# Gates in one group, dense products in pairs, two-bank vector operations in a fused cross-attention and gated-linear-attention kernel

## Chip, cores and metric

The kernel runs on one core of a Trainium2 chip. The metric is the device time of one execution in microseconds (us), as the median of several runs. The engines are named as in the profile: PE (matmul), PEld (its weight loads), DVE (vector), ACT (scalar), POOL (GpSimd), SP (which issues most DMAs).

## What is computed

The input x is 8 x 1024 rows of 512. Two blocks are applied one after the other, each with a residual. The reference, cut to what matters here (chunks of 64 rows, H = 8 heads of 64):

```
h   = einsum(rmsnorm(layernorm(x)) , W_in) + b_in ; x1 = x + depool(h, ctx)     # block 1
xn  = layernorm(x1)
q1, k1, v = xn@Wq*scale, xn@Wk, xn@Wv
q2, k2    = xn@Wqa@Wqb*scale, softmax(xn@Wka@Wkb per head)
gk1, gk2  = log_sigmoid(xn@Wg1a@Wg1b + bg1)/16, log_sigmoid(xn@Wg2a@Wg2b + bg2)/16
e = softmax(xn@We) ; one expert of 4 per row (top 1), its weight scales q2 and k2
o = gla(q1, k1, v, gk1) + sum over experts of gla(q_e, k_e, v, gk_e)             # S_t = diag(exp(gk_t)) S + k_t^T v_t
g = xn@Wga@Wgb
o = o * rsqrt(mean(o*o per head) + eps) * norm_w * (g * sigmoid(g))
out = x1 + o@Wo
```

## The kernel before

The 8192 rows are worked in 64 tiles of 128 rows. Each engine has an instruction list of its own, written by hand, and `step(i, u)` is one round of it. In round i the engines work on three tiles at once: tile a = i is in block 1, tile b = i - 1 in the projections and gates of block 2, tile c = i - 2 in attention, state and output. Rounds 4 to 63 are a loop of two rounds per pass. The order on an engine is that of the code; engines wait for each other on semaphores (`at(engine, semaphore, tile)`), and an engine that waits holds up everything behind it on its list.

PSUM has 8 banks of 128 x 512 f32, `bank[0]` to `bank[7]`, reused many times in a round.

The PE's round, in order: scores of tile c for the routed branch (`attention(k2_t, q2_t)`), the low-rank product of tile b (`low`, 12 matmuls with 260 columns), the transposes of tile a's x, the scores of the dense branch (`attention(k1_t, q1_t)`), q1 (12 matmuls of 512 columns, each a product of split fp32r parts: `times`), the output gate `z` (`up(1, ((2, 0, LORA),))`, 3 matmuls with 64 rows of weights), the dense state products of the even heads (`dense(0)`), then k1 in four parts (`keys_and_own`), each followed by two products of scores with v (`own`), and between them the q2/k2 up-projection (`up(0, ...)`, 6 matmuls with 64 rows, into two banks) and the two decay gates (`up(1, ((0, 64, GLR + 1), (1, 96, GLR + 1)))`, 6 matmuls with 17 rows, into two banks). Then `dense(1)`, the routed state products (`routed`, two halves), the two cumulative gate sums (`cum_mat`, semaphores gt1_made and gt2_made), v with four small blocks of decay products between its parts, the depool, state updates, W_in, five groups of transposes and the output product with `wo_s`.

The gates are made as log-sigmoid by steps of one bank: DVE writes min(-z, 40) to SBUF, ACT takes Exp and Ln (of 1 + x), DVE takes max(-z, that). For the output gate ACT makes the sigmoid from it with one more Exp, DVE multiplies by norm_w (`g_norm`) and POOL multiplies the two (`g_silu`). The head outputs are summed over experts by DVE from PSUM, 16 operations of 128 x 128 in each round (L1181, L1183), then the base (L1189).

The PE matmul operands of the row tiles: K = 64 matmuls lie at rows 0 or 64 of the array, the decay gates' K = 17 matmuls at rows 64 and 96.

Of the kernel before, what the change touches and what calls it, by code (L numbers as in the profile page):

```python
# [26 lines left out]
P = 128  # L27
# [13 lines left out]
WEIGHTS = 2 + 3 * KC  # L41
SELECTED = 12
SMALL = 5 + 5 + 5 + 2
# [3 lines left out]
def xattn_ffn(nc, x, ctx_in, lens, w_in, b_in, g_res, g_init, wq, wk, wv, wqa, wqb, wka, wkb,  # L47
# [14 lines left out]
    with stack:  # L62
# [3 lines left out]
        def sem(name):  # L66
            return stack.enter_context(nc.semaphore(name))

        bank = [stack.enter_context(nc.psum_tensor(f"bank{i}", [P, D], F32)) for i in range(8)]
# [26 lines left out]
        norm_s = sb("norm_s", [P, DK])  # L96
# [58 lines left out]
        gate_l = sb("gate_l", [P, 3, D])  # L155
        g_norm = sb("g_norm", [P, D])
        sig = gate_l[:, 2, :]
        g_silu = sb("g_silu", [P, D])
# [4 lines left out]
        k2_fac = sb("k2_fac", [P, H])  # L163
# [38 lines left out]
        w_stage = [[g_norm, q2, q1, k1], [x1, e1p, e1m, e2p], [o, resid, q1_t[:, :, :].rearrange("p a t -> p (a t)"), k2_exp]]  # L202
# [14 lines left out]
                  gate_l[:, :, :].bitcast(BF16).rearrange("p a n -> p (a n)")[:, 0:LC * P]]  # L217
# [9 lines left out]
            low_made low_out low_turned low_copied l_max_made l_read l_sub_made l_best_made onehot_made l_exp_made fac_made facq_made  # L227
            q1_made k1_made v_made q1_copied k1_copied v_copied
            k2_made q2_copied k2_maxed k2_subbed k2_exped k2_summed k2_reced k2_faced
            g_normed sig_made silu_made  # L230
# [4 lines left out]
            a1_made a2_made a1e_masked a1o_masked a2e_masked a2o_masked state_first o_even_made o_base_made o_half_made o_made o_sum o_sq_made kv0_made kv1_made kvd_made kv0_added kv1_added  # L235
# [3 lines left out]


        z_made = {j: sem(f"z_made{j}") for j in (1, 2)}
        z_min = [sem(f"z_min{j}") for j in range(3)]
        z_exp = [sem(f"z_exp{j}") for j in range(3)]
        z_ln = [sem(f"z_ln{j}") for j in range(3)]
        l_made = [sem(f"l_made{j}") for j in range(3)]
# [48 lines left out]
        def _(sp):  # L294
# [6 lines left out]
            for dst, src in ((w_in_rows, w_in), (wo_s, wo)):  # L301
                sp.dma_start(dst[:, :, :], src.rearrange("(c p) n -> p c n", p=P)).then_inc(s["weights_in"], 16)
# [42 lines left out]
        def _(pool):  # L345
# [9 lines left out]
            g.memset(half_z[:, :], -1.0 / NORMALIZER)  # L355
# [21 lines left out]
            def then(ins):  # L377
# [14 lines left out]
                            fill=1.0 / NORMALIZER, base=0, pattern=[[1, P]], channel_multiplier=-1))  # L392

            then(g.affine_select(out=cum_mat[64:P, :], in_=cum_mat[64:P, :], compare_op=ALU.is_gt,
                            fill=-1.0 / NORMALIZER, base=64, pattern=[[-1, P]], channel_multiplier=1))
# [11 lines left out]
            def step(i, u):  # L407
# [22 lines left out]
                if live(c):  # L430

                    at(pool, s["sig_made"], c)
                    at(pool, s["g_normed"], c)
                    at(pool, s["o_gated_made"], c - 1)
                    g.tensor_tensor(g_silu[:, :], g_norm[:, :], sig, ALU.mult).then_inc(s["silu_made"], 1)
# [6 lines left out]
                if live(c):  # L442
                    at(pool, s["o_sq_made"], c)
                    at(pool, s["silu_made"], c)
                    g.tensor_tensor(o[:, :], o[:, :], g_silu[:, :], ALU.mult).then_inc(s["o_gated_made"], 1)  # L445
                    at(pool, s["o_var_made"], c)
                    g.tensor_tensor(o_rs[:, :], o_var[:, :], minus_half[:, :], ALU.pow).then_inc(s["o_rs_made"], 1)  # L447
# [31 lines left out]
        def _(act):  # L479
# [7 lines left out]
            sc.dma_start(norm_s[:, :], norm_w.unsqueeze(0).to_broadcast([P, DK])).then_inc(s["small_in"], 16)  # L487
# [6 lines left out]
            for r0, h, src in ((0, 0, wqb), (64, 0, wkb), (0, 1, wgb), (64, 1, wg1b), (96, 1, wg2b)):  # L494
                sc.dma_start(w_up_rows[r0:r0 + src.shape[0], h, :], src).then_inc(s["small_in"], 16)
            for r0, src in ((64 + GLR, bg1), (96 + GLR, bg2)):
                sc.dma_start(w_up_rows[r0:r0 + 1, 1, :], src.unsqueeze(0)).then_inc(s["small_in"], 16)
# [13 lines left out]
            def step(i, u):  # L511
                a, b, c = i, i - 1, i - 2
                pa, pb, pc = u, 1 - u, u
                if live(a):

                    moved(act, ctx_loaded, a, pa)
                    at(act, s["ctx_var"], a - 1)
                    at(act, s["o_turned"], a - 3)
                    sc.activation(ctx_bin, ctx[:, pa, :], ACT.Square, accum_out=ctx_ss[:, :]).then_inc(s["ctx_sq"], 1)
                if live(b):  # L520
# [4 lines left out]
                if live(b):  # L525
                    at(act, s["low_turned"], b)
                    at(act, z_made[1], b - 1)
# [4 lines left out]
                if live(a):  # L532
                    at(act, s["xhat_turned"], a)
                    at(act, s["w_made"], a - 1)
                    sc.copy(xhat_hi[:, :, :], bank[0][:, :].rearrange("p (c t) -> p c t", c=KC)).then_inc(s["xhat_t_made"], 1)
# [5 lines left out]
                if live(b):  # L541
# [4 lines left out]
                    at(act, z_min[2], b)  # L546
                    sc.activation(gate_l[:, 2, :], gate_l[:, 2, :], ACT.Exp).then_inc(z_exp[2], 1)
                    at(act, z_exp[2], b)
                    sc.activation(gate_l[:, 2, :], gate_l[:, 2, :], ACT.Ln, bias=1.0).then_inc(z_ln[2], 1)
# [4 lines left out]
                    at(act, s["k1_made"], b)  # L554
                    at(act, s["kt1_made"], b - 1)
                    sc.mul(k1[:, :], bank[3][:, :], rs2[:, pb:pb + 1]).then_inc(s["k1_copied"], 1)
                    at(act, z_min[0], b)
                    sc.activation(gate_l[:, 0, :], gate_l[:, 0, :], ACT.Exp).then_inc(z_exp[0], 1)
                    at(act, z_exp[0], b)
                    sc.activation(gate_l[:, 0, :], gate_l[:, 0, :], ACT.Ln, bias=1.0).then_inc(z_ln[0], 1)  # L560
                    at(act, z_min[1], b)
                    sc.activation(gate_l[:, 1, :], gate_l[:, 1, :], ACT.Exp).then_inc(z_exp[1], 1)
                    at(act, z_exp[1], b)
                    sc.activation(gate_l[:, 1, :], gate_l[:, 1, :], ACT.Ln, bias=1.0).then_inc(z_ln[1], 1)
# [3 lines left out]
                    at(act, l_made[2], b)  # L568
                    at(act, s["silu_made"], b - 1)
                    sc.activation(sig, gate_l[:, 2, :], ACT.Exp, scale=-1.0).then_inc(s["sig_made"], 1)  # L570
                if live(b):
# [27 lines left out]

# [11 lines left out]
                if live(c):  # L611
                    at(act, s["o_turned"], c)
                    at(act, s["y_made"], c - 1)
                    sc.copy(o_t[:, :, :], bank[6][:, :].rearrange("p (c t) -> p c t", c=KC)).then_inc(s["o_t_made"], 1)  # L614
                if live(b):
# [6 lines left out]
                if live(b):  # L622
                    at(act, s["q2_turned"], b)
                    sc.copy(q2_t[:, :, :], bank[5][:, :].rearrange("p (a t) -> p a t", a=PAIRS)).then_inc(s["q2_t_made"], 1)
                if live(b):
# [13 lines left out]
        def _(pe):  # L639
# [62 lines left out]
            def step(i, u):  # L702
                a, b, c = i, i - 1, i - 2
                pa, pb, pc = u, 1 - u, u
                def attention(kt, qt, first):

                    for pr in range(PAIRS):
                        for j in range(2):
                            last = mm(bank[5 + j][:, pr * P:(pr + 1) * P], kt[rows(j), pr, :], qt[rows(j), pr, :],  # L709
                                      start=first and pr == 0, stop=not first, skip_group_check=True)  # L710
                    return last

# [12 lines left out]
                if live(a):  # L725
                    moved(pe, x_in, a, pa)
                    at(pe, s["k2_t_made"], a - 2)
                    turn(0, xs[:, pa]).then_inc(s["xhat_turned"], 1)

                    at(pe, s["tri_made"], a)  # L730
                    at(pe, s["xn_lo_made"], a - 1)
                    mm(bank[1][:, 0:P], ones_b[:, :], tri_bound[:, :], start=True, stop=True).then_inc(s["cum_made"], 1)
                if live(c):
                    at(pe, s["q1_t_made"], c)
                    at(pe, s["k1_t_made"], c)
                    at(pe, s["a2o_masked"], c)
# [7 lines left out]
                if live(b):  # L744
# [4 lines left out]
                def head_cols(pr, j):  # L749
                    return slice((2 * pr + j) * DK, (2 * pr + j + 1) * DK)  # L750

                def dense(j):

                    for pr in range(PAIRS):
                        last = mm(bank[4][:, head_cols(pr, j)], q1_t[rows(j), pr, :], state[rows(j), pr, 0, :],  # L755
                                  start=(j == 0 and pr == 0), stop=(j == 1), skip_group_check=True)
                    return last

                def own(pr, j):

                    mm(bank[4][:, head_cols(pr, j)], att1[:, j, pr, :], v[:, pc, head_cols(pr, j)],  # L761
                       start=False, stop=(j == 0), skip_group_check=True)

                def routed(half, banks):

                    for pr in (2 * half, 2 * half + 1):
                        for j in range(2):
                            last = mm(bank[banks[j]][:, (pr % 2) * NE * DK:(pr % 2 + 1) * NE * DK], q2_t[rows(j), pr, :],  # L768
                                      state[rows(j), pr, 1:SLOTS, :], start=True, stop=True)
# [522 lines left out]
```

## Time and profile before

| | us |
|---|---|
| median of 3 runs (lowest, highest) | 2835.14 (2834.14, 2835.2) |
| profiled execution: device time / span | 2835.34 / 2833.6 |
| busy PE | 2672.2 (94% of the span) |
| busy PEld | 1844.1 (65%) |
| busy DVE | 2035.6 (72%) |
| busy ACT | 1264.2 (45%) |
| busy POOL | 1116.8 (39%) |
| granted TensorE clock, mean | 0.992 of full speed |

Busy time of an engine is the sum of its instructions' spans. Matmuls are pipelined, so a busy PE is not a PE at its peak: what a matmul costs is read from the distance between the starts of two neighbours, as the chain of waits shows it. A time in brackets behind a timeline row is idle time of that engine before the row, and what ended it.

### The profile page before, as it was taken

To read this page: it belongs to the slowest core of one execution; us is meant where nothing else is said; L and a number is where in the kernel's file an instruction comes from. 1 tells how busy PE (TensorE), PEld (TensorE's weight loads), DVE (VectorE), ACT (ScalarE), POOL (GpSimd) and SP (SyncE) were. 2 spreads that over 40 slices of the span, in tenths; PEclk is the share of its full clock that TensorE was granted. 3 is DMA by queue.
4 is the path that set the end of the run, shared out by engine and by line. 5 is a ranking of instruction groups with operands and counts; after the bars stand their busy time and mean duration, and the time that the engine had idled before them with its cause. 6 is when DMAs were issued, how large, how long until landed. Compare 5 with 4: busy or idle time off the path is not lost.

```text
span 2833.6 us, 49152 instructions
## 1 busy us (share of the span) xinstructions
PE 2672.2 (94%) x16303; PEld 1844.1 (65%) x16303; DVE 2035.6 (72%) x5023; ACT 1264.2 (45%) x2576; POOL 1116.8 (39%) x869
## 2 busy tenths in 40 slices
PE   3799999999999999999999999999999999999997
PEld 2566666666666666666666666666666666666665
DVE  6577777677777677677677677677677677677675
ACT  1344444444444444444444444444444444444442
POOL 1233443443443443443443443443443443443442
PEclk9899999999999999999999999999999999999998
DMA  4000000000000000000000000000000000000000
GB/s 118 23 16 31 30 15 30 30 15 30 30 15 30 30 15 30 30 15 30 30 15 30 30 15 30 30 15 30 30 15 30 30 15 30 30 15 30 30 4 12
DMA packets 35101, 74.22 MB, mean 26 GB/s; under 512 B 7362, under 2 KB 7458, under 8 KB 35076
## 3 DMA queue, kind: packets, MB, share of 16 engines
q1 hardware_dynamic: 30640, 72.42, 7.5%
q10 hardware_dynamic: 4436, 1.49, 0.3%
q8 instruction: 13, 0.21, 0.0%
q14 instruction: 12, 0.10, 0.0%
HBM read 57.11 MB, written 16.78 MB: 26 GB/s over the span
## 4 chain that ended last, share of the span: by engine, by line
PE 74%; DVE 14%; ACT 6%; issue 6%; DVEq 0%; POOL 0%; SPq 0%; DMA 0%; POOLq 0%
PE bank L698 12%; PE bank L700 8%; PE bank L699 8%; PE bank L692 8%; PE bank L686 7%; PE bank L777 6%; PE bank L874 4%; DVE o L1183 3%; PE bank L761 3%; PE bank L709 3%; PE bank L864 2%; DVE bank L1054 2%; PE bank L893 2%; PE bank L863 2%; PE bank L853 2%
## 5 line engine op out<-in xcount | busy, mean ns | idle before, releaser
L445 POOL TENSOR_TENSOR o<-o,g_silu 128x512 f32<-128x512 f32 x64 | 81.6, 1275 | 1154.8 <-ACT o_n L585 1154.8
L1183 DVE SCALAR_TENSOR_TENSOR o<-bank,onehot_late,o 128x128 f32<-128x128 f32 x768 | 234.1, 346 | 13.5
L692 PE MATMUL bank<-wo_s,o_t 128*128 128x512 f32 x512 | 232.9, 598 | 0.3 <-ACT o_t L614 0.3
L597 ACT ACTIVATE v_e<-bank,onehot_rs 128x512 f32<-128x512 f32 x256 | 155.1, 690 | 45.7 <-PE bank L874 45.7
L761 PEld LDWEIGHTS bank<-v,att 128*128 128x128 f32 x1024 | 152.8, 190 | 23.2 <-DVE att L1083 0.7
L709 PE MATMUL bank<-q_t,k_t 64*128 64x128 f32 x2048 | 148.7, 284 | 19.5 <-DVE bank L1054 19.1
L768 PE MATMUL bank<-state,q_t 64*128 64x256 f32 x1024 | 166.6, 397 | 0.0
L1229 DVE TENSOR_TENSOR state<-state,bank 128x256 f32<-128x256 f32 x64 | 27.0, 422 | 189.1 <-PE bank L893 189.1
L1261 DVE TENSOR_TENSOR x_late<-bank,x_late 128x512 f32<-128x512 f32 x64 | 44.3, 692 | 160.3 <-PE bank L692 160.3
L447 POOL TENSOR_TENSOR o_rs<-o_var,minus_half 128x8 f32<-128x8 f32 x64 | 105.3, 1645 | 132.6 <-DVE o_var L1212 132.5
L709 PEld LDWEIGHTS bank<-q_t,k_t 64*128 64x128 f32 x2048 | 126.1, 187 | 43.5 <-issue 42.7
L692 PEld LDWEIGHTS bank<-wo_s,o_t 128*128 128x128 f32 x512 | 93.2, 192 | 93.9 <-issue 93.4
L471 POOL TENSOR_TENSOR state<-state,dec 128x1280 f32<-128x1280 f32 x64 | 149.8, 2340 | 3.9 <-DVE state L1229 3.9
L421 POOL TENSOR_TENSOR state<-state,dec_first 128x1280 f32<-128x1280 f32 x64 | 149.2, 2332 | 0.3
L698 PE MATMUL bank<-wv_hi,xn_hi 128*128 128x512 f32 x256 | 124.2, 485 | 25.3 <-DVE o L1183 25.3
L768 PEld LDWEIGHTS bank<-state,q_t 64*128 64x128 f32 x1024 | 110.9, 186 | 52.4 <-issue 47.8
L761 PE MATMUL bank<-v,att 128*128 128x64 f32 x1024 | 141.2, 261 | 0.6 <-DVE att L1083 0.6
L1161 DVE SCALAR_TENSOR_TENSOR gate_l<-bank,gate_l 128x512 f32<-128x512 f32 x192 | 131.5, 685 | 12.0 <-ACT gate_l L560 12.0
L1154 DVE TENSOR_SCALAR gate_l<-bank 128x512 f32<-128x512 f32 x128 | 82.5, 687 | 73.7 <-PE bank L777 73.7
L755 PEld LDWEIGHTS bank<-state,q_t 64*128 64x128 f32 x1024 | 128.2, 187 | 10.8
L755 PE MATMUL bank<-state,q_t 64*128 64x64 f32 x1024 | 134.3, 271 | 0.0
L416 POOL TENSOR_TENSOR rs_a<-var_a,minus_half 128x2 f32<-128x2 f32 x64 | 45.2, 706 | 224.0 <-DVE var_a L1047 224.0
(335 smaller groups left out, 7685.7 us busy)
## 6 DMA issues: line engine op xcount, KB each, us to landing
ctx<-in_ctx SPq DMA_DIRECT2D x64, 512.0 KB, 3.6
xs<-in_x SPq DMA_DIRECT2D x64, 256.0 KB, 3.6
out<-x_late SPq DMA_DIRECT2D x64, 256.0 KB, 2.0
ctx<-in_L_xattn_W_in SPq DMA_DIRECT2D x1, 1024.0 KB, 8.0
wo_s<-in_L_ffn_Wo SPq DMA_DIRECT2D x1, 1024.0 KB, 9.8
q<-in_L_ffn_Wq SPq DMA_DIRECT2D x2, 256.0 KB, 9.8
b_in_s<-in_L_xattn_b_in ACTq DMA_DIRECT2D x1, 256.0 KB
g_init_s<-in_L_xattn_g_init ACTq DMA_DIRECT2D x1, 256.0 KB
```

Source lines behind the costliest of these rows:

```text
L597: last = sc.mul(v_e[:, e, :], bank[3][:, :], onehot_rs[:, e:e + 1])
L686: last = te.transpose(bank[bk][:, k * P:(k + 1) * P], src[:, k * P:(k + 1) * P], ident[:, :])
L692: last = mm(bank[bk][:, :], lhs_t[:, k, :], w[:, k, :], start=(k == 0), stop=(k == KC - 1))
L698: mm(dst, x_hi[:, k, :], w_hi[:, k, :], start=(k == 0), stop=False)
L699: mm(dst, x_hi[:, k, :], w_lo[:, k, :], start=False, stop=False)
L700: return mm(dst, x_lo[:, k, :], w_hi[:, k, :], start=False, stop=(k == KC - 1))
L709: last = mm(bank[5 + j][:, pr * P:(pr + 1) * P], kt[rows(j), pr, :], qt[rows(j), pr, :], start=first and pr == 0, stop=not first, skip_gro ...
L755: last = mm(bank[4][:, head_cols(pr, j)], q1_t[rows(j), pr, :], state[rows(j), pr, 0, :], start=(j == 0 and pr == 0), stop=(j == 1), skip_ ...
L761: mm(bank[4][:, head_cols(pr, j)], att1[:, j, pr, :], v[:, pc, head_cols(pr, j)], start=False, stop=(j == 0), skip_group_check=True)
L768: last = mm(bank[banks[j]][:, (pr % 2) * NE * DK:(pr % 2 + 1) * NE * DK], q2_t[rows(j), pr, :], state[rows(j), pr, 1:SLOTS, :], start=True ...
L777: last = mm(bank[bk][:, :], x_part[at_row:at_row + height, half * P:(half + 1) * P], w_part[at_row:at_row + height, half, :], start=(n == ...
L1183: last = ve.scalar_tensor_tensor(part, one, onehot_late[:, pc, e:e + 1], part, ALU.mult, ALU.add)
```

## The change

- **Gates.** The output gate and both decay gates are made by one group of 9 matmuls (`up(1, three parts)`): three row tiles (rows 0 to 63, 64 to 80, 96 to 112) into three banks, for each of the three split products. They follow q1 directly.
- **Log-sigmoid.** For both decay gates at once, over two banks: ACT Abs from PSUM, Exp(-x), Ln(1 + x); DVE takes min(z, 0) minus that in one operation. Signs of `half_z` and `cum_mat` are turned. The sigmoid of the output gate has a chain of its own on ACT (Exp, Ln, Exp) behind a DVE operation `g_neg`, and DVE multiplies it with z (`silu_made`); POOL's product and `g_norm` are gone, and norm_w is multiplied into `wo_s` once, at the start.
- **Dense state products.** `dense()` issues even and odd heads alternately, into two banks (`pair_o`), all behind `own`.
- **Banks.** The 8 banks become four pairs; DVE masks, expert sums, the base sum and the gates work on two banks with one operation. The expert sums are 8 operations of 128 x 256 in place of 16 of 128 x 128.
- **Order.** On the PE the x transposes go to another bank; v is one run of 12 matmuls and its decay products go behind the state updates in the W_in loop; the x1 transposes stand between the halves of the output product; PE waits for `silu_made` before the second half of `own`, since the odd heads' bank holds z until then. On DVE the statistics of x stand behind the router's row maximum, and the xn_lo split stands ahead of the residual sum. k2's factor is folded into one operation.

On the PE, behind q1 (`w_up` are the up-projection weights, `onehot` the expert choice, `att` the masked scores); before:

```order
L777 MATMUL bank<-w_up_hi,up_hi 128x512 [waits low_copied]
L777 MATMUL bank<-w_up_lo,up_hi 128x512
L777 MATMUL bank<-w_up_hi,up_lo 128x512
L755 MATMUL bank<-state,q_t 128x64 [waits state_first]
L755 MATMUL bank<-state,q_t 128x64 x3
L805 MATMUL bank<-ident,onehot 4x128 [waits dist_made,onehot_made]
```

and of the change, with the wait for the output gate further down:

```order
L730 MATMUL pair_o<-w_up_hi,up_hi 128x512 [waits low_copied]
L730 MATMUL pair_z<-w_up_hi,up_hi 128x512 x2
L730 MATMUL pair_o<-w_up_lo,up_hi 128x512
L730 MATMUL pair_z<-w_up_lo,up_hi 128x512 x2
L730 MATMUL pair_o<-w_up_hi,up_lo 128x512
L730 MATMUL pair_z<-w_up_hi,up_lo 128x512 x2
L686 MATMUL pair_r<-wk_hi,xn_hi 128x512 [waits dist_made]
...
L707 MATMUL pair_o<-v,att 128x64 [waits res_made,silu_made]
L707 MATMUL pair_o<-v,att 128x64
L730 MATMUL pair_a<-w_up_hi,up_hi 128x512 [waits same_used]
```

The decay gates have joined the first group, the dense products have left this place, and a wait for `silu_made` stands ahead of the third part of `own` and of the q2/k2 up-projection.

On DVE, behind the masked scores (`decay_w` and `in_past` are tile a's depool weights), before:

```order
L1103 TENSOR_TENSOR xhat_lo<-bank,xhat_hi 128x512 [waits xhat_t_made]
L1108 TENSOR_SCALAR decay_w<-dist 128x128 [waits dep_made,dist_made]
L1111 TENSOR_SCALAR in_past<-dist,rs_a 128x128 [waits a_rs,dep_w_made]
...
L1125 TENSOR_SCALAR gate_l<-bank 128x512 [waits silu_made,z_made2]
L1131 TENSOR_TENSOR mask<-bank,triu 128x128 [waits gt2_made,a2o_masked,same_made]
```

and of the change, up to the operation that raises `silu_made` (`sig` is the output gate's sigmoid, L1122 the last factor):

```order
L1080 TENSOR_SCALAR onehot<-l_rank,l_best 128x4 [waits hot_turned,v_copied,l_best_made]
L1084 TENSOR_TENSOR xhat_lo<-pair_o,xhat_hi 128x512 [waits xhat_t_made]
L1089 TENSOR_SCALAR decay_w<-dist 128x128 [waits dep_made,dist_made]
L1092 TENSOR_SCALAR in_past<-dist,rs_a 128x128 [waits a_rs,dep_w_made]
L1097 TENSOR_SCALAR sig<-pair_o 128x512 [waits silu_made,z_made]
...
L1122 TENSOR_TENSOR g_silu<-pair_o,sig 128x512 [waits o_gated_made,sig_made]
L1127 TENSOR_TENSOR mask<-pair_a,triu 128x128 [waits gt2_made,a2_masked,same_made]
```

The gate's product has moved from POOL to DVE, where the depool weights of tile a stand ahead of it, and the PE now waits for it.

The core of the diff:

```diff
-                if live(b):
-                    at(pe, s["low_copied"], b)
-                    up(1, ((2, 0, LORA),)).then_inc(z_made[2], 1)
-                if live(c):
-                    at(pe, s["state_first"], c)
-                    dense(0).then_inc(s["o_even_made"], 1)
...
+                    at(pe, s["low_copied"], b)
+                    up(1, ((2, 0, LORA), (0, 64, GLR + 1), (1, 96, GLR + 1))).then_inc(s["z_made"], 1)
+                    at(pe, s["dist_made"], b + 1)
+                    keys(0)
...
+                    keys(3).then_inc(s["k1_made"], 1)
+                    at(pe, s["silu_made"], b)
+                if live(c):
+                    at(pe, s["res_made"], c - 1)
+                    own(0, 1)
+                    own(1, 1)
+                if live(b):
+                    at(pe, s["same_used"], b)
+                    up(0, ((6, 0, LORA), (5, LORA, LORA))).then_inc(s["k2_made"], 1)
+                if live(c):
+                    own(2, 1)
+                    own(3, 1)
                     at(pe, s["state_first"], c)
+                    dense().then_inc(s["o_base_made"], 1)
...
+                def dense():
+                    for pr in range(PAIRS):
+                        for j in range(2):
+                            last = mm(pair_o[:, j, pr * DK:(pr + 1) * DK], q1_t[rows(j), pr, :], state[rows(j), pr, 0, :],
+                                      start=False, stop=True, skip_group_check=True)
+                    return last
...
                     for k in range(KC):
                         last = times(bank[3][:, :], xn_hi, xn_lo, wv_hi, wv_lo, k)
-                        mm(bank[2][:, 2 * k:2 * k + 2], gate_l[:, 0, k * P:(k + 1) * P], half_z[:, :],
-                           start=True, stop=True)
...
# ACT
                     sc.mul(q1[:, :], bank[7][:, :], rs2[:, pb:pb + 1]).then_inc(s["q1_copied"], 1)
+                    at(act, s["z_made"], b)
+                    at(act, s["dec_made"], b - 1)
+                    sc.activation(gate_l[:, :, :], pair_z[:, :, :], ACT.Abs).then_inc(s["z_abs"], 1)
+                    at(act, s["g_neg"], b)
+                    sc.activation(sig[:, :], sig[:, :], ACT.Exp).then_inc(s["g_exp"], 1)
+                    at(act, s["g_exp"], b)
+                    sc.activation(sig[:, :], sig[:, :], ACT.Ln, bias=1.0).then_inc(s["g_ln"], 1)
+                    at(act, s["g_ln"], b)
+                    sc.activation(sig[:, :], sig[:, :], ACT.Exp, scale=-1.0).then_inc(s["sig_made"], 1)
+                    at(act, s["z_abs"], b)
+                    sc.activation(gate_l[:, :, :], gate_l[:, :, :], ACT.Exp, scale=-1.0).then_inc(s["z_exp"], 1)
+                    at(act, s["z_exp"], b)
+                    sc.activation(gate_l[:, :, :], gate_l[:, :, :], ACT.Ln, bias=1.0).then_inc(s["z_ln"], 1)
...
# DVE
+                    ve.tensor_tensor(both, both, over_both(mask2[:, pc, :]), ALU.mult).then_inc(s["a2_masked"], 1)
...
+                    at(dve, s["z_made"], b)
+                    at(dve, s["silu_made"], b - 1)
+                    ve.tensor_scalar(sig[:, :], bank[2][:, :], -1.0, 87.0, ALU.mult, ALU.min).then_inc(s["g_neg"], 1)
...
+                    at(dve, s["sig_made"], b)
+                    at(dve, s["o_gated_made"], b - 2)
+                    ve.tensor_tensor(g_silu[:, pb, :], bank[2][:, :], sig[:, :], ALU.mult).then_inc(s["silu_made"], 1)
...
+                    at(dve, s["z_ln"], b)
+                    ve.scalar_tensor_tensor(gate_l[:, :, :], pair_z[:, :, :], 0.0, gate_l[:, :, :], ALU.min,
+                                            ALU.subtract).then_inc(s["l_made"], 1)
...
+            then(ve.tensor_scalar(wo_s[:, :, :], wo_s[:, :, :], norm_col[:, 0:1], None, ALU.mult))
```

## Rows read from the trace of the kernel before

**Rows 1.** Timeline of PE, one round: start, length, instruction, [idle before it].

```profile
1402.04 1.16 PE L709 MATMUL bank<-q_t,k_t 64*128 64x128 f32 x16
1403.51 0.39 PE L698 MATMUL bank<-low_hi,xn_hi 128*128 128x260 f32 x1 [0.31 <-DVE xn_lo L1265]
...
1406.01 1.16 PE L709 MATMUL bank<-q_t,k_t 64*128 64x128 f32 x16 [0.30 <-DVE bank L1054]
...
1421.32 1.13 PE L831 MATMUL bank<-gate_l,cum_mat 128*128 128x512 f32 x2 [0.34 <-DVE gate_l L1161]
...
1424.97 0.50 PE L698 MATMUL bank<-wv_hi,xn_hi 128*128 128x512 f32 x1 [0.40 <-DVE o L1183]
...
1444.54 1.16 PE L709 MATMUL bank<-q_t,k_t 64*128 64x128 f32 x16
```

**Rows 2.** Chain of waits in the same round: start, time on the chain, work.

```profile
1407.54 0.23 PE bank L698
...
1410.33 0.90 PE bank L777 x3
1411.23 0.84 PE bank L755 x8
1412.07 0.20 PE bank L805
...
1412.97 0.39 PE bank L761 x4
1413.36 0.29 PE bank L698
...
1416.84 0.90 PE bank L777 x6
1417.74 0.43 PE bank L698
...
1425.93 0.12 PE bank L851 x2
1426.05 0.23 PE bank L853 x2
1426.28 0.33 PE bank L698
```

**Rows 3.** Timeline of POOL, the same round.

```profile
1404.70 0.71 POOL L416 TENSOR_TENSOR rs_a<-var_a,minus_half 128x2 f32<-128x2 f32 x1 [2.45 <-DVE var_a L1047]
1405.37 2.33 POOL L421 TENSOR_TENSOR state<-state,dec_first 128x1280 f32<-128x1280 f32 x1
1407.66 1.29 POOL L429 TENSOR_TENSOR xs<-xs,b_in_s 128x512 f32<-128x512 f32 x1
...
1410.15 0.62 POOL L441 COPY x_late<-x 128x512 f32<-128x512 f32 x1
1428.83 1.27 POOL L445 TENSOR_TENSOR o<-o,g_silu 128x512 f32<-128x512 f32 x1 [18.07 <-ACT o_n L585]
```

**Rows 4.** Timeline of DVE, one operation in two rounds.

```profile
112.90 0.23 DVE L1197 TENSOR_SCALAR k_fac<-k_rec,fac 128x8 f32<-128x8 f32 x1
...
1428.96 1.18 DVE L1197 TENSOR_SCALAR k_fac<-k_rec,fac 128x8 f32<-128x8 f32 x1
```

**Rows 5.** Timeline of ACT, the same round.

```profile
1402.70 1.06 ACT L519 ACTIVATE o_n<-ctx 128x1024 bf16<-128x1024 f32 x1
...
1412.00 0.31 ACT L538 ACTIVATE decay_w<-decay_w 128x128 f32<-128x128 f32 x1 [3.40 <-DVE decay_w L1108]
...
1413.34 0.63 ACT L547 ACTIVATE gate_l<-gate_l 128x512 f32<-128x512 f32 x1
```

**Rows 6.** Stretches near the start: length, busy time of each engine, PEclk (granted clock).

```profile
92.00:96.00 4.00, 1.75 (x10) 0.99 (x8) 2.59 (x7) 1.41 (x2) 0.56 (x1) 1.00 0.26 75
...
108.00:110.00 2.00, 0.21 (x1) 0.00 (x0) 1.93 (x4) 1.72 (x3) 0.00 (x0) 1.00 0.00 0
...
112.00:114.00 2.00, 1.93 (x4) 0.89 (x4) 1.72 (x5) 1.31 (x3) 0.61 (x1) 0.56 0.00 0
```

More of the change, by code:

```diff
@@ L748, in step @@
                     last.then_inc(s["q1_made"], 1)
[L749 to L769, printed above, removed]
-                    return last
-                def up(half, parts):
-                    for n, (x_part, w_part) in enumerate(((up_hi, w_up_hi), (up_hi, w_up_lo), (up_lo, w_up_hi))):
-                        for bk, at_row, height in parts:
-                            last = mm(bank[bk][:, :], x_part[at_row:at_row + height, half * P:(half + 1) * P],
-                                      w_part[at_row:at_row + height, half, :], start=(n == 0), stop=(n == 2))
-                    return last
+                    at(pe, s["low_copied"], b)
@@ new lines, in step @@
+                    up(1, ((2, 0, LORA), (0, 64, GLR + 1), (1, 96, GLR + 1))).then_inc(s["z_made"], 1)
+                    at(pe, s["dist_made"], b + 1)
+                    keys(0)
+                    at(pe, s["onehot_made"], b)
+                    at(pe, s["a1_masked"], b - 1)
+                    te.transpose(bank[6][0:NE, 0:P], onehot[:, :], ident[:, :]).then_inc(s["hot_turned"], 1)
+                    keys(1)
+                if live(c):
+                    at(pe, s["a1_masked"], c)
+                    at(pe, s["xhat_lo_made"], c + 2)
+                    own(0, 0)
+                    own(1, 0)
@@ L870, in step @@
                             at(pe, s["dep_copied"], c + 2)
-                        for n, pr in enumerate(prs):
+                        for which, pr in enumerate(prs):
                             for j in range(2):
                                 hd = slice((2 * pr + j) * DK, (2 * pr + j + 1) * DK)
-                                last = mm(bank[bk][rows(j), n * NE * DK:(n + 1) * NE * DK], kt2[:, hd],
+                                last = mm(bank[bk][rows(j), which * NE * DK:(which + 1) * NE * DK], kt2[:, hd],
                                           v_e[:, :, hd], start=True, stop=True)
@@ L915, in step @@
                     at(pe, s["dec_exped"], c + 1)
-                    product(2, o_t, wo_s).then_inc(s["y_made"], 1)
+                    for k in range(2):
+                        mm(bank[2][:, :], o_t[:, k, :], wo_s[:, k, :], start=(k == 0), stop=False)
                 if live(a):
@@ L920, in step @@
                     turn(1, x1).then_inc(s["xn_turned"], 1)
+                if live(c):
+                    for k in range(2, KC):
+                        last = mm(bank[2][:, :], o_t[:, k, :], wo_s[:, k, :], start=False, stop=(k == KC - 1))
+                    last.then_inc(s["y_made"], 1)
             run(pe, step)
```

367 lines of the change are left out of this document (161 added, 206 removed).

## The prediction, made before the changed kernel ran

> **What bounds the kernel now.** I read the timeline of PE first, to get one round and the gaps in it, then the chain of waits, since only the distance between starts says what a matmul costs. One round is 1402.04 to 1444.54, 42.5 us [rows 1], and 64 of them make most of the 2833.6 us. The PE waits in four places only: 0.31 for xn_lo, 0.30 for the masked scores, 0.34 for the first decay gate, 0.40 for the expert sums [rows 1]. Everything else in the round is issue time of the PE, so the PE's list is the bound and the other engines count only where they reach those waits. The sum below is made for one round and then taken 64 times, against the profiled execution (2835.34; the median 2835.14 lies 0.2 lower). Under about 0.2% (6 us) this kernel's runs do not tell a difference from none.
>
> **Taken off the PE.** (a) The output gate's three matmuls take 0.90 on the chain, and the six of the two decay gates, in two row tiles, take the same 0.90 [rows 2]: two row tiles side by side cost what one does. If a third tile does so too, the new group of nine costs 0.90, so **0.90 less**. (b) The dense state products cost 0.84 for eight passes of one row tile [rows 2], and twice that in a round (`dense(0)`, `dense(1)`). No row shows them paired. Nearest is the score product, same weights (64 x 128) and twice the columns, alternately on both row tiles: 16 passes in 1.16 [rows 1]. So the 16 paired passes cost 1.16 at most, and 0.84 at least, if they pair perfectly. The first is the nearer row, less the slower first load: 1.1, **0.55 less**. (c) An fp32r matmul of 512 columns costs 0.23 in a run, but the first behind other work more: 0.29 behind `own`, 0.43 behind a row-tile group [rows 2]. With one group fewer among the k1 parts **0.1** goes.
>
> **Moved on the PE.** v loses its four blocks of decay products (0.12 + 0.23 each) and three slower first matmuls (0.33 for 0.23): 1.7. The same blocks come back in the W_in loop behind column-tiled state products, where a block has a slower first load ahead of it as well: 0.35 to 0.45 each, 1.4 to 1.8. **Nothing** net. Splitting the output product by the x1 transposes keeps its issue time.
>
> **The four old waits.** xn_lo: ACT and DVE need 1.4 after the x1 transposes, and now half an output product (1.7) and a score product (1.16) lie between; gone, but the first load of `low` is then seen, 0.2 net. Masked scores: the statistics of x no longer stand ahead of the mask on DVE, while `low` and the x transposes cover it; 0.4 with the issue gap around it. First decay gate and expert sums: the new wait below gives ACT and DVE time for both. Counted from its end (14.4 into the round, below), PE has 0.8 of `own`, 0.9 of q2/k2, 1.1 of dense and 1.15 of routed products before the first cumulative sum, 18.3; ACT has two two-bank operations (1.06 each, from 13.7) and DVE one (1.2), 17.0: 1.3 early. The expert sums of the first half, four operations of 0.5, run from 18.3 to 20.4; v stands behind three more PE groups of 1.06, at 21.5: 1 us early. Gone: 0.34 and 0.40. Together **1.35 less**. So far 2.9 less.
>
> **The wait that is added.** PE stops ahead of the third part of `own` until `silu_made`; behind it stand the q2/k2 gate, the dense and routed products, both cumulative sums and v, so all of it slips. When does each side arrive? I count from the start of the round, 1402.04.
>
> PE: the output gate ended 9.19 into the round (1411.23) [rows 2]; with the two early waits gone 8.6, decay gates included. From there to the wait lie k1's four parts, the expert transpose, the small same-expert product and two parts of `own`: before, the stretch from the transpose to the last k1 part (1412.07 to 1417.74) is 5.67 and holds two groups of 0.90 and three of `own` (0.39) [rows 2]; less 1.80 and 0.39, plus the last part (0.75), plus a slower first part (0.2) and less one elsewhere (0.14), 4.3. PE arrives at **12.9**.
>
> The gate: ACT must first do decay, carry and the q1 copy of this round, 1.34 from the first's start to the next work (1412.00 to 1413.34) [rows 5]; then Abs over two banks (1.06 for 1024 elements), Exp, Ln, Exp at 0.63 and 0.04 for each hand-over [rows 5], then DVE's product, about 0.7: 4.9 from the start of decay. Decay waits for DVE's `dist_pos` (L1108 before). If DVE runs freely, that is done at 8.4, and the gate at 8.4 + 4.9 = 13.4: a wait of 0.6.
>
> But DVE will not run freely. The same small operation, SBUF to SBUF, took 0.23 us in a round where POOL was idle and 1.18 in a steady one [rows 4], and it ends at 1430.14, where POOL's product of 1428.83 to 1430.10 ends [rows 3]: such a DVE operation waits for POOL's to finish. POOL runs four operations in a row, 0.67, 2.3, 1.3 and 0.6 [rows 3], from the moment that it gets the variances. Before, that was 2.7 into the round; now the statistics stand behind the row maximum, which needs `low` (ends 2.8): 1.1 for the maximum and 1.1 for the statistics, 5.0. So POOL is busy from 5.0 to 9.9, just where `onehot`, `dist_pos` and `in_past` stand, three operations of that kind. The state product ends at 8.0 and frees `onehot`; xhat_lo reads PSUM and runs; `dist_pos` is held by POOL's sum until 9.3. Decay starts at 9.4, the gate is there at 9.4 + 4.9 = **14.3 to 14.4**: PE waits **1.5**.
>
> **The sum.** 0.90 + 0.55 + 0.10 + 1.35 - 1.5 = 1.4 less in a round of 42.5. 64 rounds: 90 us. The prologue gains one DVE operation over `wo_s` (2048 elements, 1.4 us) on its chain. 2835 - 90 + 1 = **2745 us**. The other added work is hidden: five more DMAs, beside a DVE chain that holds the prologue's first 38 us; the two-bank masks and sums, since DVE's whole round gets shorter. With pairing perfect and the gate 0.3 early or late, this case lies between 2720 and 2770.
>
> **Rivals.** (1) **The gate comes in time**: POOL does not hold `dist_pos` (its variances come sooner, or that form is not held). For: the long free stretches of POOL. Against: the two lengths of one operation [rows 4]. The wait falls to 0.6 or 0.8, 2.1 less in a round: 2700. (2) **The three tiles do not run side by side.** One has 64 rows and two 17, and no row of before shows such sizes together, only 64 with 64 and 17 with 17. Then the 0.90 is not saved, and each of five changes of size may cost the 0.1 to 0.2 that a first load costs behind another kind of work (0.33 or 0.43 for 0.23) [rows 2]: 2.3 to 2.8 for the group in place of 0.90. The PE then arrives at 14.3 to 14.8, the gate at 14.4 as before, because ACT's queue and not z holds it: most of the loss comes out of the wait. 1.0 to 1.4 less in a round, 2745 to 2772; I put it at 2760. The Trainium skill's page "TensorEngine Tiling (Array Packing)", Key Properties, states that changing the tiling mode, and not just the tile, drains the TensorE; 64 and 32 rows are two modes there, so by that page this rival holds, and the group saves nothing by itself. No trace here shows it yet. (3) **The clock falls** (the slower side). Near the start, after a stretch with the PE busy 0.21 of 2 us, the granted clock fell from 2.4 to 1.2 GHz, 0.56 over a stretch of 2 us [rows 6] and about as long in the next: 0.9 us lost twice, some 1.7 us. If the new wait does that in each round, 1.4 less becomes 0.3 more: 2855. Against it: a stretch of 4 us with the PE busy 1.75 kept the full clock [rows 6], and a wait of 1.5 leaves more than that. [...]
>
> **Chances.** Forecast 0.55, rival 1 0.17, rival 2 (where it lies apart from the forecast) 0.14, rival 3 0.04; 0.10 for other waits that eat half of the gain (o_n or the decay products late), 2790. Faster holds in all but rival 3 and a part of the last: 0.93; within 0.2%: 0.02; slower 0.05. Range: from rival 1 with perfect pairing (2690) to the half gain (2795).
>
> **What would show it.** In the profile of the changed kernel: nine gate matmuls in about 0.9 on the chain, or in 2.3 and more; an idle time of 1 to 2 us of PE ahead of the `own` matmul, released by DVE's g_silu; `dist_pos` (L1089) with 0.6 us or more, ending where POOL's sum into xs ends; the eight dense instructions in 1.1; no idle PE ahead of `low`, the cumulative sums and v; a round of 41.1. The prediction is wrong if the PE waits elsewhere as long (o_n transposes, output product), if the decay blocks cost more than 0.5 each, or if the clock shows under 0.99.

## The result, and the profile of the changed kernel

The changed kernel takes **2737.24 us** (median of 4 runs, 2734.5 to 2740.46) against 2834.69 before: a ratio of 0.9657, with a 95% interval of 0.964 to 0.9673. Predicted were 2745 (2690 to 2795). The profiled execution took 2739.75 us with a span of 2737.4 and a granted clock of 0.99.

Timeline of PE in the changed kernel, one round (start, length, instruction):

```profile
1398.71 1.16 PE L701 MATMUL pair_a<-q_t,k_t 64*128 64x128 f32 x16
...
1406.19 0.49 PE L730 MATMUL pair_o<-w_up_hi,up_hi 64*128 64x512 f32 x1
1406.62 0.50 PE L730 MATMUL pair_z<-w_up_hi,up_hi 17*128 17x512 f32 x2
...
1408.76 0.50 PE L686 MATMUL pair_r<-wk_hi,xn_hi 128*128 128x512 f32 x1
...
1412.79 0.40 PE L688 MATMUL pair_r<-wk_hi,xn_lo 128*128 128x512 f32 x1
1413.25 0.66 PE L707 MATMUL pair_o<-v,att 128*128 128x64 f32 x4
...
1439.64 1.16 PE L701 MATMUL pair_a<-q_t,k_t 64*128 64x128 f32 x16
```

The round is 1398.71 to 1439.64, **40.93 us** (42.5 before [rows 1], 41.1 predicted). The lengths of PE overlap; distances between starts count. The gate group shows two things. The two decay gates still go side by side (x2 in one step), but the output gate, 64 rows, does not join them: there are six steps, 0.43 apart, and the key product follows at 1408.76. From its first start to that of the key product the group takes **2.57 us**, where the prediction had 0.90 and the two old groups 0.90 each [rows 2].

Chain of waits of the same kernel, the same round (start, time on the chain, work):

```profile
1407.54 0.71 DVE decay_w L1089
...
1409.03 0.69 ACT q L538
1409.71 0.91 ACT gate_l L542
...
1412.51 0.70 DVE g_silu L1122
...
1413.25 0.66 PE pair_o L707 x4
...
1415.40 1.04 PE pair_o L714 x16
1416.44 0.92 PE pair_r L722 x8
...
1420.53 0.23 PE pair_r L686
...
1423.33 0.86 PE pair_a L836 x2
...
1427.12 0.43 PE pair_r L686
...
1434.04 0.49 PE pair_r L674 x4
...
1435.84 1.72 PE pair_o L893 x4
```

Ahead of the third `own` product the chain leaves PE and runs over DVE's `dist_pos` (written decay_w here), ACT's queue and g_silu. The gate is there at 1413.25, 14.54 into the round; predicted were 14.3 to 14.4. PE itself gets there at 1413.02 (the last key matmul starts at 1412.79 and a step is 0.23), so it waits 0.23, not 1.5. The sixteen dense products take 1.04 (predicted 1.1; 2 x 0.84 before [rows 2]). v, twelve matmuls, takes 2.80 (1420.53 to 1423.33), the W_in loop with the decay blocks 6.92.

DVE and POOL in the changed kernel, the same stretch, from the timeline of all engines:

```profile
1404.59 2.33 POOL L417 TENSOR_TENSOR state<-state,dec_first 128x1280 f32<-128x1280 f32 x1
...
1406.08 0.87 DVE L1080 TENSOR_SCALAR onehot<-l_rank,l_best 128x4 f32<-128x4 f32 x1
...
1406.89 1.27 POOL L425 TENSOR_TENSOR xs<-xs,b_in_s 128x512 f32<-128x512 f32 x1
...
1407.47 0.77 DVE L1089 TENSOR_SCALAR decay_w<-dist 128x128 f32<-128x128 f32 x1
1408.10 0.61 POOL L431 COPY x_late<-x 128x512 f32<-128x512 f32 x1
1408.16 0.63 DVE L1092 TENSOR_SCALAR in_past<-dist,rs_a 128x128 f32<-128x128 f32 x1
```

`onehot` ends at 1406.95, with POOL's state product (1406.92); `dist_pos` at 1408.24, with the sum into xs (1408.16); `in_past` at 1408.79, with the copy (1408.71). The three are held as forecast, each until 0.03 to 0.08 after the end of POOL's operation. The Trainium skill's page "SBUF — State Buffer", section "SBUF: two separate sides", states that VectorE and GpSimd share a port pair under an exclusive lock, which the loser waits out for the whole instruction; the trace agrees, 0.77 here against 0.21 for the same `dist_pos` where POOL is idle (experiment 2).

### The profile page after: what moved, and what is told of

Its sections match the earlier page's. It is cut to its first block, busy times and chain, and to the rows that moved or that the text cites. A ratio compares the mean times of both kernels' runs of the same rounds, so it can differ in the third digit from the quotient of the medians.

```text
span 2737.4 us, 48035 instructions
## 1 busy us (share of the span) xinstructions
PE 2659.9 (97%) x16303; PEld 1773.8 (65%) x16303; DVE 1956.2 (71%) x4064; ACT 1313.9 (48%) x2512; POOL 1074.0 (39%) x805
## 4 chain that ended last, share of the span: by engine, by line
PE 74%; ACT 10%; DVE 9%; issue 6%; DVEq 0%; POOL 0%; SPq 0%; DMA 0%; ACTq 0%; POOLq 0%
PE pair_r L686 5%; PE pair_a L701 5%; PE pair_r L687 4%; PE pair_r L688 4%; PE pair_a L847 4%; PE pair_o L893 4%; PE pair_o L900 4%; PE pair_o L707 3%; PE pair_o L869 3%; PE pair_a L837 2%; PE pair_o L714 2%; PE pair_z L819 2%; PE pair_z L813 2%; PE pair_o L864 2%; PE pair_a L722 2%
## 5 line engine op out<-in xcount | busy, mean ns | idle before, releaser
L707 PEld LDWEIGHTS pair_o<-v,att 128*128 128x128 f32 x1024 | 140.0, 192 | 67.2 <-DVE g_silu L1122 32.3
L588 ACT ACTIVATE v_e<-pair_r,onehot_rs 128x512 f32<-128x512 f32 x256 | 155.0, 689 | 45.5 <-PE pair_a L847 45.5
L707 PE MATMUL pair_o<-v,att 128*128 128x64 f32 x1024 | 162.9, 283 | 6.6 <-DVE att L1068 1.4
L701 PEld LDWEIGHTS pair_a<-q_t,k_t 64*128 64x128 f32 x2048 | 124.3, 187 | 59.9 <-issue 59.1
L701 PE MATMUL pair_a<-q_t,k_t 64*128 64x128 f32 x2048 | 148.7, 285 | 1.9 <-DVE pair_a L1025 1.4
L847 PE MATMUL pair_a<-v_e,kt 128*64 128x256 f32 x1024 | 125.9, 388 | 3.3 <-DVE o L1165 3.3
L686 PE MATMUL pair_r<-wv_hi,xn_hi 128*128 128x512 f32 x256 | 127.1, 496 | 0.0
L686 PE MATMUL pair_r<-w_in_hi,xhat_hi 128*128 128x512 f32 x256 | 124.8, 487 | 0.0
L686 PE MATMUL pair_r<-wk_hi,xn_hi 128*128 128x512 f32 x256 | 123.7, 483 | 0.0
L1122 DVE TENSOR_TENSOR g_silu<-pair_o,sig 128x512 f32<-128x512 f32 x64 | 44.3, 692 | 111.1 <-ACT sig L548 111.1
L893 PE MATMUL pair_o<-wo_s,o_t 128*128 128x512 f32 x256 | 121.6, 598 | 0.4 <-ACT o_t L593 0.4
L900 PE MATMUL pair_o<-wo_s,o_t 128*128 128x512 f32 x256 | 120.5, 593 | 0.0
```

The lines of the kernel that those rows point to most:

```text
L588: last = sc.mul(v_e[:, e, :], bank[3][:, :], onehot_rs[:, e:e + 1])
L686: mm(dst, x_hi[:, k, :], w_hi[:, k, :], start=(k == 0), stop=False)
L701: last = mm(pair_a[:, j, pr * P:(pr + 1) * P], kt[rows(j), pr, :], qt[rows(j), pr, :], start=first and pr == 0, stop=not first, skip_group ...
L707: mm(pair_o[:, j, pr * DK:(pr + 1) * DK], att1[:, j, pr, :], v[:, pc, head_cols(pr, j)], start=(pr == 0), stop=False, skip_group_check=True)
L847: last = mm(bank[bk][rows(j), which * NE * DK:(which + 1) * NE * DK], kt2[:, hd], v_e[:, :, hd], start=True, stop=True)
L893: mm(bank[2][:, :], o_t[:, k, :], wo_s[:, k, :], start=(k == 0), stop=False)
```

## The experiments

Six kernels' times stand against 2833.86 or 2833.88 us of the kernel before on the same chip; experiment 4 is a single run, so its time has no interval. Line numbers of edited kernels differ by a few.

**1. The gates apart.** Theory: the group's 2.57 is in the shade of the gate's wait. Rival: it costs what it takes.

```diff
-    up(1, ((2, 0, LORA), (0, 64, GLR + 1), (1, 96, GLR + 1))).then_inc(s["z_made"], 1)
+    up(1, ((2, 0, LORA),))
+    up(1, ((0, 64, GLR + 1), (1, 96, GLR + 1))).then_inc(s["z_made"], 1)
```

> The changed kernel with the gate group put back into two: first the output gate's three matmuls, then the decay gates' six, still behind q1. In the changed kernel the group of nine takes 2.57 us on PE (1406.19 to 1408.76), six steps of 0.43 with no overlap of the 64-row and the 17-row tiles. Theory A (the way over DVE, held by POOL, and ACT to silu_made sets when PE goes on; the group lies in the shade of that wait): the group falls to about 1.8, the idle time of PE ahead of the third part of own grows from 0.2 to about 1.0 us, and the time stays within 8 us of the changed kernel's 2737. Rival B (the length of the gate group sets the round): 0.77 us less in each of 64 rounds, 2688. Rival C (tiles overlap in the group of nine too, and the trace only draws them apart): the group gets longer and the time rises by up to 40 us.

Measured: 2736.77 us (2735.52 to 2737.57), ratio 0.9658 [0.9642, 0.9674], the time of the changed kernel. Timeline of PE in this kernel:

```profile
1397.21 1.16 PE L701 MATMUL pair_a<-q_t,k_t 64*128 64x128 f32 x16
...
1404.69 0.50 PE L730 MATMUL pair_o<-w_up_hi,up_hi 64*128 64x512 f32 x1
1405.03 0.39 PE L730 MATMUL pair_o<-w_up_lo,up_hi 64*128 64x512 f32 x1
...
1405.57 0.50 PE L730 MATMUL pair_z<-w_up_hi,up_hi 17*128 17x512 f32 x2
...
1406.47 0.51 PE L686 MATMUL pair_r<-wk_hi,xn_hi 128*128 128x512 f32 x1
...
1411.77 0.66 PE L707 MATMUL pair_o<-v,att 128*128 128x64 f32 x4 [0.88 <-DVE g_silu L1123]
```

Apart, the same nine matmuls take 1.78 (1404.69 to 1406.47): a step within one shape takes 0.23, or 0.34 if it is the first one behind a change, and the step at the change takes 0.31, so a change of shape costs about 0.2 in all. The 0.8 saved comes back whole, as 0.88 of idle PE ahead of the `own` product, which starts 14.56 into the round (1397.21 to 1411.77), against 14.54 in the changed kernel. So theory A holds: the gate sets the round, and the group is in its shade. Rival B's 2688 falls with the time, rival C with the shorter group.

**2. POOL's order.** The product of the state with its first decay is moved ahead of the square roots, so that it no longer lies beside `onehot` and `dist_pos`. Theory: the hold moves the gate. Rivals: the gate group alone sets the round, or those operations are slow for another reason than POOL. In short form:

```diff
+    state *= dec_first            # with its two waits
     rs_a = var_a ** -0.5
-    state *= dec_first            # with its two waits
```

> The changed kernel with two operations of POOL swapped: the state's first product (2.33 us) goes ahead of the power that makes rs_a, so that it runs at the start of the round and not while DVE makes onehot, dist_pos and in_past. Theory A: DVE's onehot and dist_pos lose most of their 0.87 and 0.77 us, dist_pos ends about 0.9 us sooner, g_silu is done at about 13.7 us into the round in place of 14.5; PE then arrives last because of its gate group, so only its wait of 0.2 us goes: 10 to 15 us less, 2722 to 2728. Rival B (the gate group alone): no change beyond 4 us. Rival D (those DVE operations are slow for another reason than POOL): their lengths and the time stay.

Measured: 2740.62 us (2740.26 to 2741.3), ratio 0.9672 [0.9656, 0.9688], no gain. Timeline of DVE in this kernel:

```profile
1406.09 0.38 DVE L1080 TENSOR_SCALAR onehot<-l_rank,l_best 128x4 f32<-128x4 f32 x1
...
1406.99 0.21 DVE L1089 TENSOR_SCALAR decay_w<-dist 128x128 f32<-128x128 f32 x1
...
1411.78 0.69 DVE L1122 TENSOR_TENSOR g_silu<-pair_o,sig 128x512 f32<-128x512 f32 x1 [0.99 <-ACT sig L548]
```

The hold is mostly gone: 0.38 and 0.21 instead of 0.87 and 0.77 (`onehot` still ends with POOL's copy, at 1406.45), so rival D falls. The gate is done at 1412.47, 13.75 into a round that starts at 1398.72, and PE, which comes at 14.31, does not wait for it. The round is 40.58, 0.35 shorter, worth 22 us; yet the time did not fall. Rival B had that number, but not its reason, since the round did get shorter. The granted clock tells where the gain went: 0.979 over the run, against 0.99. Windows of this kernel: one gate group and the stretch behind it, and the same a round earlier (length, busy us of PE, PEld, DVE, ACT, POOL, then PEclk):

```profile
299.50:302.10 2.60, 2.60 (x10) 1.10 (x9) 1.27 (x5) 1.40 (x3) 0.32 (x1) 1.00 0.00 0
302.10:305.40 3.30, 3.30 (x12) 2.51 (x11) 2.25 (x9) 3.12 (x5) 0.00 (x0) 0.53 0.00 0
...
258.90:261.50 2.60, 2.60 (x10) 1.10 (x9) 1.24 (x5) 1.40 (x3) 0.30 (x1) 1.00 0.00 0
261.50:264.90 3.40, 3.40 (x20) 2.53 (x19) 2.26 (x9) 3.21 (x5) 0.00 (x0) 1.00 0.00 0
```

Right behind the group the clock drops from 2.4 to 1.2 GHz and the key product runs at half speed, with no gap of PE ahead of it; a round earlier, behind the same group, it does not. Between 138 and 2682 us the profile holds sixteen such drops, one in every fourth or fifth round. The round with this one is 42.15 (score product to score product, 292.05 to 334.20), the round before it 40.58 (251.47 to 292.05): 1.6 each, 25 us together if all cost the same. That accounts for the missing 22.

**3. Both edits.**

> Both edits together: gate group in two and the state's first product first on POOL. Theory A, two paths of equal length that meet at the wait for silu_made: only both together bring the gain, about 0.9 to 1.0 us in a round, 2672 to 2682, more than the sum of the two alone. Rival B: 2688, as with the first edit alone. If the waits behind (decay gates, expert sums) now end last, 2690 to 2710 and an idle PE ahead of the cumulative gate sums or of v.

Measured: 2670.25 us (2666.91 to 2671.7), ratio 0.9425 [0.9409, 0.9441], a round of 39.92 (1401.79 to 1441.71) and a clock of 0.992, with no drop inside the loop. Theory A holds, 2 us below its range. Either edit alone gave nothing, together they give 67 us: freeing the gate (2) makes the group's length count, shortening the group (1) makes PE arrive earlier, and the drops do not come. About 22 of the 67 us were already in experiment 2's shorter round and went to the drops there. In this kernel the key matmul ahead of the wait starts at 1415.07 and `own` at 1415.33: gate and PE arrive together.

**4. Dense products unpaired**, on the changed kernel: all eight of one bank, then all of the other.

```diff
-    for pr in range(PAIRS):
-        for j in range(2):
+    for j in range(2):
+        for pr in range(PAIRS):
             last = mm(pair_o[:, j, ...], q1_t[rows(j), pr, :], state[rows(j), pr, 0, :], ...)
```

> The changed kernel with the dense state products in the old order of heads (four even, then four odd), still in two banks. They stand behind the wait for silu_made, so their whole difference is seen. If pairing halves the row tiles' time, the eight instructions take about 1.65 us in place of 1.04 and the time rises by 0.6 us in each of 64 rounds, 2777. If the gain came from the two banks and not from the alternation, or there was none, 2737 and 1.0 us on the chain.

Measured: 2789.05 us in one run, 12 more than expected, with a clock of 0.98 and fifteen drops behind the gate group as in experiment 2. A round without a drop takes 41.43 (1397.56 to 1438.99, first dense product to first dense product), 0.50 more than in the changed kernel. Experiment 7 parts the two.

**5. Gates of one shape.** On the kernel of experiment 2 (all three gates in one group), the two decay gates become tiles of 64 rows with zero weights in the rows that are not theirs.

```diff
-    up(1, ((2, 0, LORA), (0, 64, GLR + 1), (1, 96, GLR + 1))).then_inc(s["z_made"], 1)
+    up(1, ((2, 0, LORA), (0, 64, 64), (1, 64, 64, 2))).then_inc(s["z_made"], 1)   # 2: third block of weights
```

> The kernel with the state's first product moved behind the decay product's square roots on POOL, and all three gates in one group as in the changed kernel, but with the two decay gates as 64-row tiles (rows 64 to 127, weights padded with zeros, a third block of weights for the second): every tile of the group now has the same shape, the outputs are unchanged. Theory A, that it is the change of shape from 64 to 17 rows that keeps the tiles from lying side by side (0.43 us a step in the changed kernel, 0.23 between tiles of one shape): the 64-row gate runs beside the decay tiles, which alone set the time, 6 steps of 0.22, so the group takes 1.3 to 1.6 us instead of 2.57. Rival B, that three products into three banks do not lie side by side whatever their shape: nine steps of 0.23, 2.1 us. The round is 40.58 in the kernel without this edit, so A gives 39.4 to 39.7 if the gate is in time and 2640 to 2665 us; B gives 40.1 and 2680 to 2690 us. Of the falls of the granted clock that cost the kernel without this edit about 27 us: if the long switching group brings them, none is left here under A; if another stretch of the round brings them, they stay, and the time is 2665 to 2690 even under A.

Measured: 2669.77 us (2667.86 to 2669.98), ratio 0.9419 [0.9403, 0.9434]; a round of 39.92 (1401.29 to 1441.21 at the output product), a clock of 0.991, no drop inside the loop. Timeline of PE, the group:

```profile
1412.74 0.50 PE L734 MATMUL pair_o<-w_up_hi,up_hi 64*128 64x512 f32 x1
1412.75 0.49 PE L734 MATMUL pair_z<-w_up_hi,up_hi 64*128 64x512 f32 x1
1413.08 0.39 PE L734 MATMUL pair_o<-w_up_lo,up_hi 64*128 64x512 f32 x1
...
1414.33 0.51 PE L690 MATMUL pair_r<-wk_hi,xn_hi 128*128 128x512 f32 x1
...
1418.36 0.40 PE L692 MATMUL pair_r<-wk_hi,xn_lo 128*128 128x512 f32 x1
1418.80 0.66 PE L711 MATMUL pair_o<-v,att 128*128 128x64 f32 x4
```

With one shape the output gate starts with a decay gate, at most 0.01 apart, and the group takes 1.59, inside A's 1.3 to 1.6. So it was not the three banks, which are the same here, that kept the output gate apart. The edit changes the shape, and with it the number of row tiles, from three to two: both decay gates now lie on rows 64 to 127 and go one after the other, so the group has six steps, as the mixed one has. Whether three row tiles of one shape would all go side by side was not run. What the shape costs can be estimated from the three groups, each with six steps, counted up to the key product: 2.57 with six changes of shape, 1.78 with two (experiment 1), 1.59 with one, about 0.2 for a change. The drops of the clock are gone with the long group. The time missed A's 2640 to 2665, since PE waits again: at 1418.59 it is ready, `own` starts at 1418.80. Chain of waits of this kernel:

```profile
1414.58 0.69 ACT q L542
1415.27 0.91 ACT gate_l L546
...
1418.06 0.70 DVE g_silu L1127
```

What is late is not z (the group ended at 1414.33) but ACT's queue, with the decay gates' Abs of 0.91 ahead of the output gate's activations.

**6. Abs behind the gate's activations**, on the kernel of experiment 5.

```diff
-    gate_l = Abs(pair_z)
     sig = Exp(sig); sig = Ln(sig + 1); sig = Exp(-sig)
+    gate_l = Abs(pair_z)
```

> The kernel with same-shaped gate tiles, and ACT's Abs over the two decay gates behind the gate's three activations instead of ahead of them. The gate's chain loses the Abs (0.9 to 1.0 us) ahead of its first Exp, and the decay chain loses nothing that waits: z_exp and z_ln follow the Abs as before. If the gate is still late for the first own products there, this takes the wait out: 0.1 to 0.5 us a round, 6 to 30 us of the whole, 2630 to 2650 us. Rival: the gate is in time already and TensorE alone sets the round: no difference, within 0.2 per cent of the kernel with Abs ahead. A third: the logarithms come later by the same 0.9 us and the cumulative sums wait for them; then it is slower by up to 0.5 us a round.

Measured: **2652.61 us** (2650.96 to 2655.51), ratio 0.9361 [0.9345, 0.9376], 17 us under experiment 5 (2.6 above the top of the expected range) and the fastest version here. Timeline of all engines in this kernel:

```profile
1398.06 1.16 PE L705 MATMUL pair_a<-q_t,k_t 64*128 64x128 f32 x16
...
1406.75 0.69 DVE L1127 TENSOR_TENSOR g_silu<-pair_o,sig 128x512 f32<-128x512 f32 x1 [0.81 <-ACT sig L549]
...
1407.94 0.40 PE L692 MATMUL pair_r<-wk_hi,xn_lo 128*128 128x512 f32 x1
1408.18 0.55 PE L711 MATMUL pair_o<-v,att 128*128 128x64 f32 x4
...
1437.67 1.16 PE L705 MATMUL pair_a<-q_t,k_t 64*128 64x128 f32 x16
```

The gate is done at 1407.44, 0.7 before PE is there (1408.17); the round is 39.61, so both rivals fall (no difference; slower by late logarithms).

**7. Dense products unpaired, on the kernel of experiment 3**, with the edit of experiment 4.

> The kernel with the gates apart and the state's first product moved (2670 us, no falls of the clock inside the loop), and the sixteen dense state products in the order of before, all of one bank and then all of the other, instead of alternating. Theory: neighbours in one bank do not lie side by side, so the sixteen take 1.65 instead of 1.04 us, 0.6 a round, 39 us of the whole: 2705 to 2713 us, with a clock of 0.99. Rival: part of the 52 us that the unpaired order cost on the changed kernel was the falls of the clock, and these come from the dense products themselves: then they show here too, and the time is 2720 to 2740 us. A second rival: the pairing is worth little and the round fills from elsewhere: 2670 to 2690 us.

Measured: 2702.35 us (2699.14 to 2704.18, 3 runs), ratio 0.9534 [0.9518, 0.955], a clock of 0.991 and no drop inside the loop. Chain of waits of this kernel, dense and routed products:

```profile
1435.11 1.20 PE pair_o L714 x13
...
1436.53 1.03 PE pair_r L722 x7
1437.56 1.06 PE pair_z L814 x2
```

Unpaired, dense and routed products together take 2.45; paired they take 1.96 (1.04 and 0.92, on the chain of experiment 3 as on that of the changed kernel). That is 0.49 a round, and 32.1 us were measured (64 x 0.5). It is less than the 0.6 expected because the last unpaired dense products lie among the first routed ones. So 32 of experiment 4's 52 us are the pairing, and the first rival falls here; the other 20 roughly fit its fifteen drops (24, at 1.6 each).

## Why the prediction was right, and where it was not

The time (8 us off) and the round (40.93 for 41.1) were right, the mechanism in part. Two terms were wrong: the gate group by 1.67 too little and the wait by 1.27 too much. That they nearly cancel is no luck, since the gate's path sets the round (experiment 1) and its arrival was forecast right. The 0.4 that is left between them is made up by savings that the forecast did not count or counted too low, and that is luck.

- **(a) failed.** "If a third tile does so too, the new group of nine costs 0.90": it does not, and costs 2.57, so the term is 0.77 added instead of 0.90 off. That is rival 2's mechanism and its price (2.3 to 2.8). The cost is that of changing shape: with the changes taken out by order alone the group takes 1.78 (experiment 1), and with one shape, in two row tiles, the output gate lies beside a decay gate and it takes 1.59 (experiment 5). The Trainium skill's page "TensorEngine Tiling (Array Packing)", Key Properties, states that a change of the tiling mode, not of the tile, drains the TensorE; the trace agrees in the cost, 0.43 a step where 64 and 17 rows alternate against 0.23 within a shape (experiment 1), though no row shows the drain itself.
- **The added wait** was placed right (third `own`, released by g_silu, 14.54 into the round, DVE held by POOL) and sized wrong: 0.23 instead of 1.5, since PE came 1.4 later for the longer group. The gate's side was right: POOL's copy ends 10.00 into the round (9.9 forecast), and from the start of decay to the gate it is 4.93. The terms listed for that stretch add up to 5.1 and not to its 4.9; the Abs, counted at 1.06, takes 0.91 on the chain. Rival 2 said that the loss would come out of the wait, and experiment 1 shows that it does. Its total, 2745 to 2772, lies above 2737 because of the old waits and the end of the round, below.
- **(b)** 1.1 was 1.04. What the pairing is worth is 0.50 a round by experiment 7, against 0.55.
- **(c)** I did not isolate its 0.1.
- **Moved decay blocks**: v fell from 4.73 to 2.80 and the W_in loop rose from 5.03 to 6.92, +1.89 - 1.93: nothing net, as forecast.
- **The four old waits** are gone. From the start of the first score product to that of the output gate it was 8.22 (1402.04 [rows 1] to 1410.26) and is now 7.48 (1398.71 to 1406.19), 0.74 less where 0.6 was counted; first cumulative sum and v start without a gap on the chain (0.34 and 0.40 before).

Timeline of PE before, the output gate's first matmul:

```profile
1410.26 0.50 PE L777 MATMUL bank<-w_up_hi,up_hi 64*128 64x512 f32 x1
```

Chain of waits before, from the end of v to the output product:

```profile
1429.70 0.96 PE bank L863 x2
...
1433.59 0.43 PE bank L698
...
1438.62 0.58 PE bank L686 x4
...
1440.74 3.44 PE bank L692 x8
```

- **The sum.** Gates +0.77, dense -0.64, wait +0.23, early waits -0.74, later waits -0.74, moved blocks -0.04: -1.16 of the -1.57 measured. The other 0.4 lies late in the round, where the forecast had no term: depool and state updates fell from 3.89 (1429.70 to 1433.59) to 3.79 (1423.33 to 1427.12), and the transposes ahead of the output product from 2.12 (1438.62 to 1440.74) to 1.80 (1434.04 to 1435.84). Why these two got shorter was not tested. In the prediction's last sum, 2835 - 90 + 1 is 2746 and not 2745.
- **Rival 1** (2700): its condition, DVE free of POOL, was made in experiment 2. The gate came at 13.75 (13.4 expected there; ACT now stands idle for 0.20 ahead of the Abs until the gate group is done), but with the 2.57 group the time did not fall; with the group shortened as well it did, to 2670.
- **Rival 3**: the changed kernel's clock is 0.99. The mechanism named there, a drop that the new wait brings in each round, did not occur; the drops of experiments 2 and 4 came behind a stretch in which PE had work. Rows 6 leave out 110 to 112: in the kernel before, PE stood idle for 2.68 us up to 110.89, and had work again when the clock fell.

## What to carry to other kernels

Before counting row tiles as side by side, look whether they have one shape: 64 with 64 or 17 with 17 went together, 64 with 17 cost 0.43 a step, and here padding with zeros was cheaper than changing. A loss that a later wait swallows costs nothing until that wait is mended: two edits that each gave nothing gave 67 us together, so when one gain fails to show, look at what arrives second at the same wait, and at the granted clock. Three small VectorE operations on SBUF ended within 0.1 us of the GpSimd operation beside them; moving one GpSimd operation took 0.5 us off each of the first two, though the time fell only with the second edit.

## What the hardware showed that I had not expected

In the kernels of experiments 2 and 4 the granted clock dropped to half behind the group of mixed tiles, in experiment 2 with PE shown busy for 2.60 of 2.60 us ahead of it and no gap; 16 and 15 times, at about 1.6 us each. None of the kernels with the gates apart or of one shape showed a drop inside the loop, with or without POOL's new order. What stays open: the changed kernel has the same group and no drop in the loop either, so the group is not enough by itself. The three kernels with the mixed group differ in their round, 40.58 and 41.43 with drops and 40.93 without; whether that decides, and why about every fourth or fifth round is hit, was not found. The busy share of PE alone does not show how fast it works: the mixed group counts as fully busy, at 0.43 a step where 0.23 is seen within a shape.
